# A first pair's features: blocks 1 and 2 turned by a transposing DMA in place of TensorE

### What does this kernel compute?

```python
off1 = make_offset(conv3x3(x, tm1_w, tm1_b), conv3x3(x, tr1_w, tr1_b))
out = deform_conv(x, off1, dcn1_w)
out = jax.nn.relu(batchnorm(out, bn1_g, bn1_b))
off2 = make_offset(conv3x3(out, tm2_w, tm2_b), conv3x3(out, tr2_w, tr2_b))
out = deform_conv(out, off2, dcn2_w)
out = batchnorm(out, bn2_g, bn2_b)
return jax.nn.relu(out + residual)
...
# deform_conv: four corners of each place, then all nine taps at once
cols = corner(y0i, x0i, (1 - wy) * (1 - wx)) + corner(y0i, x0i + 1, (1 - wy) * wx) + corner(y0i + 1, x0i, wy * (1 - wx)) + corner(y0i + 1, x0i + 1, wy * wx)
return jnp.einsum('nckhw,ock->nohw', cols, w.reshape(Co, C, K))
```

### What does the change do?

In a layer's first pair `turn_first` makes the four products of block 0 alone. The other eight slices go by one `dma_start_transpose` that SyncE starts when the pair's features are complete, ahead of its other work of the layer. VectorE's two copies out of `z_ps` are gone. `build` of block 1 now waits for `feats_turned`, operation 10 of the second pair waits for both `feats_turned` and `first_turned`, and `weigh` of block 2 no longer waits for the copies.

```diff
--- before.py
+++ after.py
@@ -261,14 +261,12 @@
 
             return T - 1 - 2 * layer
 
-        def turned(T, layer):
-
-            return 16 * (T - layer)
-
-
-        turned_ps = ((acc_ps[:, 0, 0:2 * P], acc_ps[:, 1, 0:2 * P]),
-                     (z_ps[:, 1, 0:2 * P], z_ps[:, 1, 2 * P:4 * P]),
-                     (z_ps[:, 0, 0:2 * P], z_ps[:, 0, 2 * P:4 * P]))
+        def turned(T):
+
+            return 16 * (T + 1)
+
+
+        turned_ps = (acc_ps[:, 0, 0:2 * P], acc_ps[:, 1, 0:2 * P])
 
         def move_taps(eng, taps, shifted):
 
@@ -297,20 +295,21 @@
                     sp.wait_ge(places_done, T)
                 move_taps(sp, SP_TAPS, shifted_by_sp)
 
-            def turn_feats(T, parity):
+            def turn_feats(T, parity, first_slice=0):
 
                 sp.wait_ge(feat_step, FEAT_OPS * (T + 1))
                 sp.sem_inc(turn_gate, 1)
                 wait(sp, built, BLOCKS * (T - 1))
                 sp.sem_inc(turn_gate, 1)
-                sp.dma_start_transpose(feat_rows[:, parity, :, :],
-                                       feats[:, :, :, :].rearrange("p n j f -> p (n j f)")).then_inc(feats_turned, 16)
+                sp.dma_start_transpose(feat_rows[:, parity, first_slice:, :],
+                                       feats[:, first_slice:, :, :].rearrange("p n j f -> p (n j f)")).then_inc(feats_turned, 16)
 
             sp.wait_ge(cleared, 8)
             for rows in PIXEL_ROWS:
                 sp.dma_start(moved[rows, :], consts[rows, CONST_COLS:CONST_COLS + HW]).then_inc(pixels_in, 16)
             for layer in range(2):
                 first = PAIRS * layer
+                turn_feats(first, 0, SLICES)
                 shift(first + 2, layer)
                 turn_feats(first + 1, 1)
 
@@ -511,8 +510,8 @@
                 copy_conv(first + 1, layer, 0)
                 pad(first + 2, 0, 2, layer)
                 copy_Z(first, 0, 1)
-                act.wait_ge(first_turned, BLOCKS * layer + 1)
-                act.activation(feat_rows[:, 0, 0:2, :].rearrange("p n q -> p (n q)"), turned_ps[0][0],
+                act.wait_ge(first_turned, layer + 1)
+                act.activation(feat_rows[:, 0, 0:2, :].rearrange("p n q -> p (n q)"), turned_ps[0],
                                ACT.Copy).then_inc(rows_by_act, 1)
                 rectify_first_half(first)
                 copy_taps(first + 2, layer)
@@ -644,16 +643,13 @@
                                        combine_taps[halves[i], :], start=True, stop=True)
                 mm.then_inc(places_done, 1)
 
-            def turn_first(T, layer, b):
+            def turn_first(T):
 
                 wait(pe, feat_step, FEAT_OPS * (T + 1))
-                if b == 0:
-                    wait(pe, raw_ready, T)
-                else:
-                    wait(pe, z_copied, BLOCKS * T + 2)
-                for n in range(4):
-                    mm = pe.matmul(turned_ps[b][n // 2][:, n % 2 * P:(n % 2 + 1) * P],
-                                   feats[:, 4 * b + n, :, :].rearrange("p j f -> p (j f)"), ident16, start=True, stop=True)
+                wait(pe, raw_ready, T)
+                for n in range(SLICES):
+                    mm = pe.matmul(turned_ps[n // 2][:, n % 2 * P:(n % 2 + 1) * P],
+                                   feats[:, n, :, :].rearrange("p j f -> p (j f)"), ident16, start=True, stop=True)
                 mm.then_inc(first_turned, 1)
 
             def places_of_pixels(T):
@@ -683,11 +679,11 @@
             def build(T, parity, b, layer, is_first=False, products=range(6)):
 
                 if products[0] == 0:
-                    if is_first:
+                    if is_first and b == 0:
                         wait(pe, rows_by_act, layer + 1)
-                        wait(pe, rows_by_dve, 3 * layer + b + 1)
-                    elif b == 0:
-                        wait(pe, feats_turned, turned(T, layer))
+                        wait(pe, rows_by_dve, layer + 1)
+                    elif b == (1 if is_first else 0):
+                        wait(pe, feats_turned, turned(T))
                     wait(pe, S_by_act, HALVES * (BLOCKS * T + b))
                     wait(pe, S_by_dve, HALVES * (BLOCKS * T + b))
                     pe.sem_inc(pe_gate, 1)
@@ -700,10 +696,8 @@
                 if products[-1] == 5:
                     mm.then_inc(built, 1)
 
-            def weigh(T, parity, b, layer, is_first=False):
-
-                if is_first and b == BLOCKS - 1:
-                    wait(pe, rows_by_dve, 3 * (layer + 1))
+            def weigh(T, parity, b, layer):
+
                 if b == 0:
                     wait(pe, flattened, T + 1)
                 wait(pe, z_copied, BLOCKS * T + b)
@@ -762,18 +756,16 @@
                 places_of_pixels(first + 1)
                 places(first + 1)
                 weigh(first, 0, 1, layer)
-                turn_first(first, layer, 0)
+                turn_first(first)
                 build(first, 0, 0, layer, True)
                 conv_taps(first + 2, 0, layer, first + 1)
-                turn_first(first, layer, 1)
-                turn_first(first, layer, 2)
 
                 def first_pair(T):
 
                     sample(T, 0, 0, range(4), layer + 1)
                     build(T, 0, 1, layer, True)
                     sample(T, 0, 0, range(4, 6))
-                    weigh(T, 0, 2, layer, True)
+                    weigh(T, 0, 2, layer)
                     conv_taps(T + 3, 1, layer, T + 1)
                     sample(T, 0, 1, range(4))
                     build(T, 0, 2, layer, True)
@@ -948,12 +940,9 @@
                                                 row_weight[:, :, :].unsqueeze(3).broadcast_to([P, SPOTS, 2, 2]),
                                                 dist[:, :, 1, :].unsqueeze(2).broadcast_to([P, SPOTS, 2, 2]), ALU.mult)
                     elif op == 10:
-                        if isinstance(T, int) and T == layer * PAIRS:
-                            wait(dve, feats_turned, turned(T - 1, 0) if layer else 0)
-                        elif isinstance(T, int) and T == layer * PAIRS + 1:
-                            wait(dve, first_turned, BLOCKS * (layer + 1))
-                        else:
-                            wait(dve, feats_turned, turned(T - 1, layer))
+                        wait(dve, feats_turned, turned(T - 1))
+                        if isinstance(T, int) and T == layer * PAIRS + 1:
+                            wait(dve, first_turned, layer + 1)
                         ins = dve.tensor_tensor(taken[:, :, :, ROW_CODES],
                                                 flags[:, :, 0, 0:8].rearrange(by_slot, j=BLOCK_TAPS),
                                                 flags[:, :, 0, 8:16].rearrange(by_slot, j=BLOCK_TAPS), ALU.subtract)
@@ -997,16 +986,6 @@
             dve.wait_ge(cleared, 8)
             for layer in range(2):
                 first = PAIRS * layer
-                def copy_rows(b):
-                    dve.wait_ge(first_turned, BLOCKS * layer + b + 1)
-                    if b == 0:
-                        dve.tensor_copy(feat_rows[:, 0, 2:4, :].rearrange("p n q -> p (n q)"),
-                                        turned_ps[0][1]).then_inc(rows_by_dve, 1)
-                    else:
-                        dve.tensor_copy(feat_rows[:, 0, 4 * b:4 * b + 4, :].rearrange("p n q -> p (n q)"),
-                                        z_ps[:, BLOCKS - 1 - b, :]).then_inc(rows_by_dve, 1)
-
-
                 lower = xpad[0][:, 1 + H // 2:H + 1, 1:W + 1]
                 lines = slice(HW // 2, HW)
                 if layer == 0:
@@ -1025,11 +1004,10 @@
 
                 features(first, range(1, FEAT_OPS + 1), layer)
                 features(first + 1, range(1, 2), layer)
-                copy_rows(0)
+                dve.wait_ge(first_turned, layer + 1)
+                dve.tensor_copy(feat_rows[:, 0, 2:4, :].rearrange("p n q -> p (n q)"), turned_ps[1]).then_inc(rows_by_dve, 1)
                 features(first + 1, range(2, 4), layer)
                 rectify(first, 0, 0)
-                copy_rows(1)
-                copy_rows(2)
                 features(first + 1, range(4, FEAT_OPS + 1), layer)
 
                 def body(T, parity, index):
```

### Where does the old version spend its time?

The page is one execution under the profiler, slowest core; times in us unless marked ns, Lnnn a source line. Parts: engine busy times, 40 slices in busy tenths (PEclk is TensorE's granted clock), DMA queues, the critical chain, the costliest instruction groups (busy, mean ns, idle before and its releaser), DMA issues.

```text
span 430.1 us, 19151 instructions
## 1 busy us (share of the span) xinstructions
PE 401.0 (93%) x7763; PEld 347.5 (81%) x7763; DVE 314.7 (73%) x870; ACT 326.9 (76%) x421; POOL 110.9 (26%) x241
## 2 busy tenths in 40 slices
PE   4979999999999999999988999999999998999970
PEld 4756779999999999999866677888888887998860
DVE  4649868888877777777438888877777776777445
ACT  2627778888888888888736778888888887888745
POOL 6203223222222222238001422222222222220000
PEclk9999999999999999999999999999999999999995
DMA  6300241211222222222000251222222222222005
GB/s 222 80 2 11 52 83 35 45 37 40 46 44 45 45 44 44 48 50 40 4 2 4 56 70 28 51 44 44 45 44 44 46 48 46 48 50 38 4 2 195
DMA packets 59417, 20.75 MB, mean 48 GB/s; under 512 B 51686, under 2 KB 59196, under 8 KB 59372
## 3 DMA queue, kind: packets, MB, share of 16 engines
q1 hardware_dynamic: 54476, 17.68, 19.6%
q0 software_dynamic: 4896, 2.43, 2.2%
HBM read 3.23 MB, written 2.10 MB: 12 GB/s over the span
## 4 chain that ended last, share of the span: by engine, by line
PE 84%; DVE 8%; issue 2%; DMA 2%; ACT 2%; POOL 1%; SPq 0%; DVEq 0%; ACTq 0%; POOLq 0%
PE acc_ps L742 56%; PE z_ps L715 12%; PE build_ps L698 8%; PE side_ps L643 3%; PE side_ps L632 2%; DMA xs<-in_x 1%; PE build_ps L579 1%; PE acc_ps L589 1%; ACT raw L554 1%; DVE feats L966 1%; DVE flags L934 1%; DVE S L980 1%; DVE feat_rows L1006 1%; PE acc_ps L621 1%; POOL moved L278 0%
## 5 line engine op out<-in xcount | busy, mean ns | idle before, releaser
L742 PE MATMUL acc_ps<-S,Z 64*64 64x256 f32 x4608 | 292.7, 377 | 3.0 <-issue 1.9
L742 PEld LDWEIGHTS acc_ps<-S,Z 64*64 64x64 f32 x4608 | 226.2, 133 | 31.9 <-issue 7.8
L481 ACT ACTIVATE S<-build_ps,minus 128x1024 f32<-128x1024 f32 x190 | 201.4, 1112 | 35.6 <-PE build_ps L698 35.4
L715 PE MATMUL z_ps<-wz,xflat 64*64 64x192 f32 x1536 | 106.7, 328 | 0.0
L698 PE MATMUL build_ps<-feat_rows,cst 64*64 64x512 f16 x576 | 82.3, 377 | 1.1 <-DVE feat_rows L1003 1.1
L474 ACT ACTIVATE Z<-z_ps 128x768 f32<-128x768 f32 x96 | 78.1, 813 | 4.9 <-PE z_ps L715 4.9
L715 PEld LDWEIGHTS z_ps<-wz,xflat 64*64 64x64 f32 x1536 | 74.8, 132 | 7.0 <-issue 0.9
L980 DVE TENSOR_SCALAR S<-build_ps 128x512 f32<-128x512 f32 x96 | 66.1, 689 | 18.7 <-PE build_ps L698 16.9
L278 POOL DMA_DIRECT2D moved<-conv_sb x140 | 70.7, 512 | 22.6 <-POOL conv_sb L370 15.5
L982 DVE TENSOR_SCALAR S<-build_ps 128x512 f32<-128x512 f32 x96 | 65.4, 681 | 0.0
L987 DVE COPY raw<-acc_ps 128x256 f32 (+1 forms) x32 | 13.6, 424 | 65.2 <-PE acc_ps L742 65.2
(11 more groups left out here) (111 smaller groups left out, 288.2 us busy)
## 6 DMA issues: line engine op xcount, KB each, us to landing
xs<-in_x SPq DMA_DIRECT2D x4, 512.0 KB, 6.8
out<-raw SPq DMA_DIRECT2D x7, 256.0 KB, 2.5
moved<-conv_sb POOLq DMA_DIRECT2D x56, 11.2 KB, 1.6
moved<-conv_sb SPq DMA_DIRECT2D x56, 11.2 KB
moved<-conv_sb POOLq DMA_DIRECT2D x56, 11.3 KB, 1.6
wz<-in_dcn_w POOLq DMA_DIRECT2D x2, 288.0 KB, 4.6
feat_rows<-feats SPq DMA_TRANSPOSE x30, 3.7
moved<-conv_sb SPq DMA_DIRECT2D x28, 12.0 KB
```

The costliest lines, as they stand in the source:

```text
L481: act.activation(S[:, (parity + b) % 2, half, 0:ACT_TAPS, :], build_ps[:, 0:ACT_TAPS, :], ACT.Relu, bias=minus2[:, :], scale=1.0 if half = ...
L715: mm = pe.matmul(z_ps[halves[c], i, h * BLOCK_COLS:(h + 1) * BLOCK_COLS], xflat[parity][halves[i], pixels], wz[halves[i], layer, h, b * BL ...
L742: mm = pe.matmul(acc_ps[halves[i], g, 0:HW], Z[halves[g], slot, i, half, j * C:(j + 1) * C], S[halves[g], slot, half, j, :].rearrange(by_i ...
```

### How fast was the old version?

| what | before |
|---|---|
| time, median of 3 executions | 431.51 us (430.46, 431.51 and 432.10) |
| span of the profiled execution, first to last instruction | 430.1 us |
| TensorE matmul busy | 401.0 us, 93% of the span |
| TensorE weight load busy | 347.5 us, 81% |
| ScalarE busy | 326.9 us, 76% |
| VectorE busy | 314.7 us, 73% |
| GpSimd busy | 110.9 us, 26% |
| chain that ended last, by engine | TensorE 84%, VectorE 8%, issue 2%, DMA 2%, ScalarE 2%, GpSimd 1% |
| mean granted TensorE clock | 0.989 |

### Did it help?

Run time stayed within half a per cent, down by 0.44%.

| | time, median | executions | span of the profiled one |
|---|---|---|---|
| before | 430.63 us | 22 | 430.1 us |
| changed | 428.92 us | 22 | 426.2 us |

The ratio is 0.9956, with a 95% interval of 0.9944 to 0.9968: 1.7 us between the medians, 0.44%. The kernel is a little faster.

The account below looks back on a forecast made before the run. The prediction took VectorE as the pace at each layer's start and TensorE after that; TensorE's waits of 0.89 us in layer 0 and 0.81 us in layer 1 give 1.7 us off 431.5, so 429.8 us, 8 in 10 between 428.7 and 431.3.

Parts of the forecast that it names:

- the term that gave the forecast: Start of each layer: TensorE can use only what it stood, 0.89 us in layer 0, 0.81 in layer 1; sum 1.7 us.
- TensorE's eight products are worth nothing: Layer's first pair: eight small products leave TensorE, which then waits for ScalarE's first tap anyway; nothing counted.
- the transposing DMA comes in time: Rows land at about 39.1 us, before block 1's build at 39.72 and operation 10 at 39.67; about 0.6 us left.
- a late landing: Transpose landing after 5.2 us delays block 1's build by about 0.9 us, eats the whole gain; kernel about 431.7 us.
- the prediction had 1.28: VectorE's stream at a layer's start: everything behind the two removed copies can come 1.28 us earlier.
- The 0.53 us: Layer 0's start: TensorE's stand for the first half of VectorE's rectifying of block 1.
- the second wait: Layer 0: TensorE's weight load stands 0.36 us ahead of the product needing the rectifying's second half; same assumed in layer 1.
- the gain is kept to the end: After each layer's start TensorE is the pace, so the summed 1.7 us stays to the kernel's end.

### Why was the prediction right, and where a term was not?

The cause is that two VectorE copies left the stream that paces the start of each layer. VectorE copied the turned blocks 1 and 2 out of PSUM, 1.28 us, between its work on the second pair's features and the rectifying that TensorE waits for. With the two copies alone put back into the changed kernel, feeding nothing, it took 430.85 us beside 430.93 for the kernel before on the same chip: the whole gain was gone. With one of them back it took 430.08 us, about half the gain.

The forecast was a gain of 1.7 us, and the medians differ by 430.63 - 428.92 = 1.71 us. That the two agree so closely is in part luck: the term that gave the forecast was too small, and the profiles gained more, about 2.3 us. The forecast time of 429.8 us was 0.9 us too long, because it starts from the 431.51 us of three executions where 22 have a median of 430.63.

Point by point, with times counted from the end of a layer's first features:

- The prediction said that TensorE's eight products are worth nothing, because TensorE stands for ScalarE's first tap there. That held. With the products alone put back the time was 429.01 us on one chip, where the kernel before took 430.93, and 429.65 us on another, where the changed kernel beside it took 429.51; the means over all executions are 429.25 and 429.23 us, and from the spread of the two sets I estimate that this difference is known to about 0.6 us.
- It said that the transposing DMA comes in time, with about 0.6 us to spare, counting 3.7 us to landing. It had about 1.1 us to spare: eight slices landed in 3.2 us and 3.1 us. The risk it named, a late landing, is real: in one profiled execution with the products back it landed 4.9 us after issue, TensorE waited 0.61 us for it, and about 0.7 us of that layer's 1.2 us were lost.
- It said that TensorE can use 0.53 + 0.36 = 0.89 us in layer 0 and 0.81 us in layer 1, since that is what it was seen to stand for VectorE's rectifying. This term was too small. VectorE's second features came 1.20 us earlier in layer 0 and 1.21 in layer 1 (the prediction had 1.28), and VectorE's copy of the first pair's sums out of `acc_ps` (below: the sums are kept) started 1.22 and 0.97 us earlier. The 0.53 us was read from the matmul rows, where the last products before the wait, 0.38 us each, reach into the idle time. The weight loads ahead of the same products stood longer, 0.95 us in layer 0 and 0.88 us in layer 1, as the timeline of the kernel before has it:

```profile
43.44 0.24 PEld L742 LDWEIGHTS acc_ps<-S,Z 64*64 64x64 f32 x8 [0.95 <-issue]
...
239.24 0.24 PEld L742 LDWEIGHTS acc_ps<-S,Z 64*64 64x64 f32 x8 [0.88 <-issue]
```

With the second wait the weight loads stood 0.95 + 0.36 = 1.31 us in layer 0, near the 1.22 us gained, and 1.24 us in layer 1. With one copy put back they still stood 0.47 + 0.19 = 0.66 us in layer 0, 0.65 us less than before, and the sums were kept 0.60 us earlier than before. The Trainium skill, Perfetto Trace Analysis, section "Tensor Engine Instruction (MATMUL, LD_WEIGHTS)", states that the ends of TensorE's instructions are computed by the profiler and not observed. These rows fit that: 0.53 and 0.95 us for the same wait.

- It said that the gain is kept to the end, because TensorE is the pace afterwards. The profiles bear that out. From the end of layer 0's first features to the last instruction the kernel before took 430.1 - 35.2 = 394.9 us, and the changed kernel 392.6 us in each of its two profiles, about 2.3 us less; the first pairs' sums had gained 1.22 + 0.97 = 2.19 us in the one and 1.22 + 1.05 = 2.27 us in the other. TensorE does meet a new wait: it reaches its work for the fourth pair's places before the shifted taps that SyncE and GpSimd move there by small DMAs have landed, and stood 0.15 us in layer 0 and 0.68 us in layer 1 for them (0.33 and 0.25 us in the second profile). But a wait behind it shrank, from 0.88 to 0.29 us in layer 0 and from 0.48 us to nothing in layer 1, and from the first to the second pair's kept sums the changed kernel took 11.84 and 11.73 us (12.18 and 11.56 in the second profile), the kernel before 12.20 and 11.62. On balance the new wait takes nothing back. The run that gave GpSimd one of the four moves that SyncE issues for each pair made another wait and took 439.34 us, so it does not tell what the new wait is worth.

Two things stay open. The profiles gained about 2.3 us, the medians 1.71 us, and 1.69 us where the changed kernel was run again. A profile is one execution, and executions of the kernel before spread from 428.5 to 432.8 us; what the other executions lose is in no trace. The two profiles with the products put back, whose medians are those of the changed kernel, were only 1.2 and 0.5 us shorter than the one before over the same stretch. And layer 1's first pair gained 0.25 us less than layer 0's. Of that 0.20 us is there when TensorE loads the weights of block 2's build, 7.97 us after the features in layer 0 and 8.17 us in layer 1, where both took 9.17 us before; no wait in the rows accounts for it.

The Trainium skill, VectorE: DVE Perf Modes, section "The three transpose paths", gives a 128x128 transpose of bf16 as 390 ns on TensorE and 1309 ns by DMA, and PSUM as the place where TensorE's goes. The durations here agree on which is longer, 0.62 us for eight products against 3.2 us to landing. The kernel is faster with the longer one: the products' results lay in PSUM and cost VectorE 1.28 us, while in the changed kernel's profiles nothing waited for the DMA.

### What carries over to other kernels?

Price a transpose by what it costs the engine that paces the stretch, evacuation from PSUM included; a path that is five times longer is free where its result is wanted later than it lands. Read how long TensorE stands from its weight loads as well as its matmuls. When two traces are compared, count from an event just ahead of the change, and ask where in its kernel's spread each traced execution lies: here 1.56 us of a 3.9 us difference lay before the change, and the medians are 1.7 us apart.

### What was not expected of the hardware?

The transposing DMA of eight slices was traced fourteen times, twice in each of the seven profiles that have it. Thirteen landed 3.1 or 3.2 us after issue, and one, in a kernel that issued it from the same place, needed 4.9 us. That is 1.7 us more, and more than the 1.1 us that the changed kernel had to spare; what held it up is not known.
